# Four routing groups of eight token tiles and a last expert phase of 23 row tiles

**Profile.** One profiled execution on the slowest core, in us unless ns is written; L12 is line 12 of the kernel. 1 busy time (PEld: TensorE's weight loads), 2 busy tenths in 40 slices (PEclk: granted clock), 3 DMA queues, 4 the chain that ended last, 5 costly groups with the idle time before them and its releaser, 6 DMA issues.

```text
span 231.9 us, 4528 instructions
## 1 busy us (share of the span) xinstructions
PE 190.1 (82%) x1068; PEld 157.4 (68%) x1068; DVE 151.9 (66%) x647; ACT 127.5 (55%) x353; POOL 99.9 (43%) x133
## 2 busy tenths in 40 slices
PE   6789888999999899999999959997875969994000
PEld 2667666788889688889888858975654758883000
DVE  0274455468877978977979788599879447877000
ACT  2014655656778377685768634546652648788300
POOL 6001212121225422476562705162677746777770
PEclk9999999999999999999999995899999799999555
DMA  4960503940072050251420126121748667741210
GB/s 116 368 198 0 181 4 124 318 160 35 0 275 89 3 181 1 78 201 70 138 71 1 68 83 179 47 74 36 226 136 271 217 170 220 242 144 58 99 41 0
DMA packets 21225, 28.56 MB, mean 123 GB/s; under 512 B 3117, under 2 KB 16942, under 8 KB 21072
## 3 DMA queue, kind: packets, MB, share of 16 engines
q1 hardware_dynamic: 17168, 19.34, 26.3%
q0 software_dynamic: 3456, 8.66, 10.2%
q10 hardware_dynamic: 576, 0.26, 0.7%
HBM read 18.52 MB, written 10.65 MB: 126 GB/s over the span
## 4 chain that ended last, share of the span: by engine, by line
PE 52%; DVE 21%; issue 8%; SPq 5%; POOL 4%; DMA 4%; ACT 3%; DVEq 1%; POOLq 1%; ACTq 0%
PE bank L990 20%; PE bank L1006 8%; PE pair_banks L1040 5%; PE bank L1117 4%; POOL out L504 4%; PE bank L1065 4%; DMA w_raw<-in_WfkT 3%; PE bank L967 2%; DVE neg_s L679 2%; DVE xTs L672 2%; PE bank L1030 2%; PE pair_banks L1117 2%; PE bank L1050 2%; DVE yc L868 2%; DVE ctxn L717 2%
## 5 line engine op out<-in xcount | busy, mean ns | idle before, releaser
L990 PE MATMUL bank<-wkq,xTs 128*128 128x512 f32 (+1 forms) x198 | 52.9, 403 | 4.6 <-DVE xTs L672 3.3
L504 POOL DMA_INDIRECT out<-o_sb,xs_id x39 | 37.9, 972 | 20.7 <-ACT o_sb L599 12.1
L990 PEld LDWEIGHTS bank<-wkq,xTs 128*128 128x128 f32 x198 | 34.3, 190 | 13.9 <-DVE xTs L672 6.4
L567 ACT ACTIVATE ek<-neg_s,neg_max 128x256 f32<-128x256 f32 x32 | 16.3, 509 | 46.3 <-DVE neg_max L679 46.3
L488 POOL TENSOR_TENSOR esum<-esum,ekn 128x256 f32<-128x256 f32 x24 | 17.7, 737 | 55.7 <-ACT ekn L539 55.7
L495 POOL DMA_INDIRECT routed_rows<-x,row_of x32 | 32.7, 1022 | 20.6 <-DVE row_of L779 12.5
L1117 PE MATMUL bank<-w_sb,xsT 128*128 x128 | 35.7, 404 | 4.9 <-DVE yc L868 2.8
L1006 PE MATMUL bank<-ekn,x_sb 128*128 128x256 f32 x128 | 32.5, 380 | 0.3 <-ACT ekn L539 0.3
L1117 PEld LDWEIGHTS bank<-w_sb,xsT 128*128 128x128 f32 x128 | 23.2, 202 | 9.2 <-issue 7.1
L679 DVE CUSTOM_DVE_ANT_0 neg_s<-bank,bk_row 128x256 f32<-128x256 f32 x32 | 13.6, 424 | 24.1 <-PE bank L990 23.8
L1006 PEld LDWEIGHTS bank<-ekn,x_sb 128*128 128x128 f32 x128 | 24.0, 188 | 4.9 <-issue 0.7
(11 more groups left out here) (124 smaller groups left out, 319.4 us busy)
## 6 DMA issues: line engine op xcount, KB each, us to landing
xs<-routed_rows SPq DMA_DIRECT2D x39, 132.0 KB, 2.8
xT_sb<-in_xT SPq DMA_DIRECT2D x8, 512.0 KB, 4.8
x_sb<-in_x SPq DMA_DIRECT2D x8, 512.0 KB, 4.0
w_sb<-in_W SPq DMA_DIRECT2D x2, 1024.0 KB, 10.4
routed_rows<-filler SPq DMA_DIRECT2D x8, 132.0 KB
bias_sb<-in_b SPq DMA_DIRECT2D x1, 1024.0 KB, 6.3
out<-o_sb,xs_id POOLq DMA_INDIRECT x39, 2.6
routed_rows<-x,row_of POOLq DMA_INDIRECT x32, 2.5
```

Source lines behind the costliest of these rows:

```text
L504: pool.indirect_dma_start(out=out, out_offset=bass.IndirectOffsetOnAxis(ap=xs_id[:, n:n + 1], axis=0), in_=o_sb[:, n % Y_RING, :], in_offs ...
L990: last = pe.matmul(proj_ps[t % 2][:, part, :], xTs[:, t % XT_RING, xi, c, :], wkq[:, wi, c, part, :], start=(xi + wi + c == 0), stop=((xi, ...
```

**Starting point.**

| what | value |
|---|---|
| median of 3 runs | 234.51 us (234.27 to 239.74) |
| profiled execution, its own time | 233.59 us |
| span of the profile | 231.9 us |
| busy: TensorE, VectorE, ScalarE, GpSimd | 190.1, 151.9, 127.5, 99.9 us |
| VectorE busy, 100 to 140 and 160 to 180 us | 32.81 of 40, 17.25 of 20 us |
| TensorE busy and granted clock, 176 to 180 us | 1.24 us, 1.00 |
| TensorE busy and granted clock, 180 to 184 us | 4.00 us, 0.57 |
| routing scatter, issue to landing | 2.5 us, 32 of them |
| load of a row tile, issue to landing | 2.8 us, 39 of them |
| store of a result tile, issue to landing | 2.6 us, 39 of them |

**Reference program.**

```python
x = L0_attn_hidden_states                       # (4, 1024, 256), float32
x = _layernorm(x + _L0_attn_ref(x, ...))        # linear attention with softmaxed q and k, 16 heads

scores  = jnp.einsum('bsd,td->bst', x, jnp.sign(tile_sigs))     # T = 8 experts
idx     = jnp.argmax(scores, axis=-1)
all_out = jnp.einsum('bsd,tde->bste', x, W) + b[None, None]
out     = jnp.take_along_axis(all_out, idx[:, :, None, None], axis=2)[:, :, 0, :]
x = _layernorm(x + out)
```

**Change tried.** The 32 token tiles are routed in four groups of eight, where they were routed in one of eight and six of four. The cut at 28 token tiles and its phase of four row tiles go, and these four join the last phase, which grows from 19 to 23 row tiles. The last phase begins at slot 108 where it began at 104 (its last tile at slot 130, before at 122). The last group's scatters, of token tiles 24 to 31, stand in slots 95 to 102; before, tiles 24 to 27 stood in slots 87 to 90 and 28 to 31 in 95 to 98. The slots of row tiles 0 to 15 stay as they were.

```diff
--- before.py
+++ after.py
@@ -47,7 +47,7 @@
     return max(front_slot(t) + 3, kv_slot(b - 1) + 2 if b else 0)
 
 
-GROUP_SIZES = [8, 4, 4, 4, 4, 4, 4]
+GROUP_SIZES = [8, 8, 8, 8]
 GROUP_FIRST = [sum(GROUP_SIZES[:g]) for g in range(len(GROUP_SIZES))]
 GROUP_MOST = max(GROUP_SIZES)
 
@@ -57,8 +57,8 @@
 
 
 
-CUTS = [16, 24, 28, 32]
-ROW_TILES = [8, 8, 4, 19]
+CUTS = [16, 24, 32]
+ROW_TILES = [8, 8, 23]
 PHASE_FIRST = [sum(ROW_TILES[:k]) for k in range(len(CUTS))]
 WORD = 8
 WORD_FIRST = [sum(-(-c // WORD) for c in ROW_TILES[:k]) for k in range(len(CUTS) + 1)]
@@ -71,7 +71,8 @@
 
 
 def c_slot(n):
-    return EARLY_SLOT + 2 * n if n < PACED else EARLY_SLOT + 2 * PACED + n - PACED
+    late = 8 if n >= PHASE_FIRST[-1] else 0
+    return EARLY_SLOT + 2 * n if n < PACED else EARLY_SLOT + 2 * PACED + n - PACED + late
 
 
 def group_of(n):
```

**After the run.** The kernel now needs 5.7% more time.

The changed kernel took 247.76 us (median of 5 runs, 247.64 to 251.28) and the kernel before, with two more runs beside it, 236.56 us (5 runs, 234.27 to 239.74). The ratio of the two is 1.057 (95% interval 1.046 to 1.069): the change makes the kernel slower by between 4.6 and 6.9 per cent.

A forecast was written before the change was run, and what follows sets the result against it. Bound: the last expert phase waits for every routing scatter, then GpSimd's indirect result stores set the end. Sum: 234.5 + 4.9 (later last store) + 0.6 (slow start) = 240.0, shaded to 239.6 us, between 236.0 and 243.0.

The forecast's parts named there:

- The front: Routing up to the last group's row numbers: forecast at about 171.5 us, against 173.05 before.
- a saving on VectorE: Fewer routing steps and one table less: some 7 us less busy, of which 1.5 us reaches the path.
- The last group's scatters: GpSimd before the last phase: eight scatters with four stores between, eleven steps of 1.28 us instead of four, 9.0 us more.
- the padding work: Serial work of the DMA queue that hid the rest before the last phase, whose first rows came at 188.40 us.
- The way from the gate to the first store: Last phase: first tile normalised 10.0 us after TensorE's start near 191.1, about 201.5, with the stores following.
- a slow start: TensorE at the last phase: longer idling ahead of it lowers the clock, 0.6 us added.
- Twenty-three stores in a row: End of the last phase on GpSimd: 23 stores at 1.28 us, the last starting at 229.6, 4.9 us later than before.
- The other side: If nearly all of Vector's 7 us reach the path, only padding gates the last phase: about 235.5 us; no separate chance.
- shaded by 0.4: Final sum: 240.0 us taken down to 239.6 because the front may gain more.

**Why the prediction was wrong.**

The forecast was 239.6 us (236.0 to 243.0), slower by over 2 per cent as the likeliest case; measured were 247.76 us. The direction was right, the size far off.

**The main cause.** The kernel is slower mainly because groups of eight scatters are issued late and between result stores on GpSimd's in-order program, and two phases of expert work wait for their last scatter. With the routing groups of before under the new phases the median was 240.6 us (ratio to before 1.010); with all groups of eight, 247.8 (1.057). With groups of eight kept and only the scatters of the third and fourth group moved ahead of the stores, it was 240.4 us (1.011). That edit changes neither the number of scatters nor of row tiles. By these ratios, each to runs of the kernel before in the same set, it takes back nearly all that the larger groups cost. The traces show less of it: from the first group's row numbers to the last result store the changed kernel took 13.4 us more than the kernel before, the one with the groups of before 4.4 and the one with the scatters moved 8.5. So by this measure the order accounts for 4.9 of 8.9 us. Of the other 4.1 us, 0.5 lie before the third group's row numbers, 2.2 between those and the last ones, where TensorE still waited 2.64 us for the second phase, and 1.6 in the last phase, whose start came 0.2 sooner after its row numbers. What makes up these 4.1 us was not isolated.

**The front was forecast 1.5 us earlier; it ended 2.5 us later. This is the step that failed most.** The prediction looked only at the last group and took the early part of the change as a saving on VectorE. But the third group of eight gates the second phase. Its row numbers came at 154 us, six scatters followed, then a result store that waited for ScalarE, and the last two scatters started at 165.47 and 166.75. TensorE waited 5.63 us for the first row tile of the second phase, with the last token tiles behind it in its program. With early groups of eight and last groups of four, the front (first to last row numbers) was 79.23 us against 75.14 with groups of four, and the ratio 1.035 against 1.010. The saving was sized well: VectorE had 7.2 us less of routing and tables, where some 7 had been forecast, and up to the third group's row numbers the front was 1.3 us shorter than before (53.62 us against 54.88). Behind them 3.8 us were lost (25.67 against 21.92).

**The last group's scatters were foreseen, and their mechanism holds.** Eleven steps of 1.28 us from the first scatter to the eighth were forecast, 14.1 us; measured were 14.04 (181.27 to 195.31 us). The last phase was forecast 19.6 us after the row numbers and came 20.5 after them (15.4 before): the first scatter started 1.7 us after the row numbers, because stores that waited for ScalarE still stood ahead, where 0.2 had been allowed. With only the last group of eight this stretch was 20.55 us; with the eight scatters in one slot, 15.46. That the padding work, the gate of before, is hidden now was right too.

The Trainium skill, page "DMA: Bandwidth & Descriptors", section "Anatomy of one DMA — SWDGE (gpsimd) path", says that a DMA engine does not wait on a semaphore: the wait is on the issuing sequencer, before dispatch. The trace agrees: GpSimd stood idle from 162.21 to 164.19 us for the store's operand, while the two scatters behind it had had their row numbers since 154.

**The way from the gate to the first store was under-sized, by a misread line.** The prediction took 10.0 us from the first transpose of the last phase to "the first of them normalised" (198.38 us in the trace of before), let the stores follow 0.4 behind, and added 0.6 for a slow start: 11.0 us. But 198.38 is the 20th of the 39 normalisations, row tile 19, the last of the phase ahead: 19 more follow it, and the last phase has 19 row tiles. Row tile 20, the first of the last phase, was normalised at 199.12 and stored at 201.71, behind older stores that kept GpSimd busy. So the stretch was 13.27 us before; it is 13.95 in the changed kernel (200.07 to 214.02), and 13.80 with the groups of before under the new phases. Most of the missing time was in the kernel before already. Its lines:

```profile
188.44 0.44 PE L1104 MATMUL pair_banks<-ident,xs 128*128 128x128 f32 x2 [1.85 <-DMA xs<-routed_rows]
188.84 1.13 PE L1117 MATMUL bank<-w_sb,xsT 128*128 x4
199.12 0.60 ACT L599 ACTIVATE o_sb<-yc,c_nmr,c_rstd 128x256 f32<-128x256 f32 x1
201.71 0.97 POOL L504 DMA_INDIRECT out<-o_sb,xs_id  x1 [0.30 <-ACT xs_id L584]
```

And those of the changed kernel:

```profile
200.07 0.69 PE L1105 MATMUL bank<-ident,xs 128*128 128x128 f32 x2 [9.50 <-DMA xs<-routed_rows]
202.48 2.07 PE L1118 MATMUL bank<-w_sb,xsT 128*128 x4
204.77 1.91 PE L1118 MATMUL pair_banks<-w_sb,xsT 128*128 x4
206.84 1.03 PE L1118 MATMUL bank<-w_sb,xsT 128*128 x4
214.02 0.97 POOL L505 DMA_INDIRECT out<-o_sb,xs_id  x1 [10.08 <-ACT o_sb L600]
```

What the change adds is a pipeline that has run empty. Before, a product of the phase ahead stood 0.40 us behind the first transpose. Now the four tiles of that phase were gone, TensorE had been idle for 9.5 us, and the first product came 2.4 us after the transpose. The first tile was normalised 12.25 us after the first transpose, at 212.32, where it was 10.68. To the first store that is only 0.7 us more, since GpSimd had no older stores left. The granted clock was 0.50 from 200 to 204 us, the lower of its two levels, and the first two products took 2.07 and 1.91 us, where later ones took 1.03. Forty dummy matmuls in the gap did not help: the products stayed slow (1.98 and 1.69 us), so how much of the time the clock alone costs stays open.

The Trainium skill, page "TensorE: Matmul & The Clock Gate", section "Part 1: The HAM clock gate", calls the throttled clock the default, which activity releases. The trace agrees: with TensorE busy again since 202.48 us, the clock was 0.54 from 204 to 207 us and 1.00 from 207 on.

**Twenty-three stores in a row.** The pace of 1.28 us was right: the first of them starts at 214.02 us and the 23rd at 242.10, 22 steps of 1.28. Four more row tiles after the gate are four more steps, 5.1 us, before anything is saved elsewhere. With the groups of before under the new phases the front got 1.7 us shorter (75.14 us against 76.80) and the last phase started nearly as soon after its row numbers (15.85 us against 15.39), so that its trace shows 4.4 us more in all; the ratio of its runs, 1.010, shows about half of that.

**The other side**, the saving on VectorE reaching the path and only the padding gating the phase, did not come about; the kernel with the groups of before under the new phases comes nearest to it, and even that is not faster than before.

**In a sum.** Front 4.0 us later than forecast (2.5 later instead of 1.5 earlier), scatters to phase 0.9, and from the phase's first transpose to the last store 42.0 instead of 39.1 with the allowance for the slow start, 2.9: together 7.8, against 247.8 - 239.6 = 8.2 missed (the forecast had been shaded by 0.4). That the two meet so closely is in part luck: the forecast stood on a median of 234.5 us for the kernel before, which with two more runs is 236.56.

**What to carry to other kernels.**

When a batch of work is made larger, ask of every batch, and not only of the last, who waits for its last element, and list the instructions of the issuing engine between the first and the last of that batch: here one result store that waited for ScalarE held back two scatters, two scatters held back TensorE, and TensorE held back the end of the front. On an in-order engine, put what opens a gate ahead of what only empties a buffer, when neither is free of waits; here that alone was worth 7.4 us by the medians. When a latency is read off a trace, count the instructions to be sure which tile a line belongs to, and read up to the instruction that the sum goes on from: here the line was that of the tile ahead, and the first store stood 3.3 us behind it.

**What the runs showed of the hardware.**

- Forty dummy matmuls, at a granted clock of 1.00 for 8.80 us, did not keep TensorE at it: from 198.5 to 202.5 us it was busy for 1.39 us only (transposes of 0.44 us, with waits between) and the clock still 1.00, and from 202.4 to 206.4 us, busy again, it stood at 0.57 and the products took 1.98 and 1.69 us. From 200 to 210 us the mean was 0.83, where it was 0.66 without the dummies.
- GpSimd's indirect DMAs, where none waited, kept one pace, 1.28 us from start to start, for scatters and stores alike: in the changed kernel's last stretch (214.02 to 242.10 us, 22 steps) as well as in the one with eight scatters in a row (180.50 to 189.44 us, seven steps).
- Equal code took unequal time before the change acts: the first group's row numbers came between 95.94 and 100.28 us in the eight profiles, a spread of 4.3 us. That is as much as one of the three parts of the change costs, so that two profiles can only be compared from a common event on.
